# Another split of early expert weights, and router logits and ranks made batch by batch

### Which function is being tuned?

```python
def _L0_xattn_ref(c, q, w_cq, b_cq, w_c, b_c, w_q, b_q, W_l, b_l):
    cq = jnp.einsum('bcd,bqd,d->bcq', c, q, w_cq) + b_cq
    s = (c @ w_c + b_c)[:, :, None] + (q @ w_q + b_q)[:, None, :] + cq
    a = jax.nn.softmax(s, axis=2)
    c2q_att = jnp.einsum('bcq,bqd->bcd', a, q)
    b_att = jax.nn.softmax(jnp.max(s, axis=2), axis=1)
    q2c_att = jnp.einsum('bc,bcd->bd', b_att, c)[:, None, :]
    x = jnp.concatenate([c, c2q_att, c * c2q_att, c * q2c_att], axis=-1)
    return x @ W_l.T + b_l

def _L0_ffn_ref(x, W_gate, W_in, b_in, W_out, b_out):   # 8 experts, 2 per token
    gate_logits = jnp.einsum('bpd,de->bpe', x, W_gate)
    top_w, top_idx = jax.lax.top_k(gate_logits, K)
    top_w = jax.nn.softmax(top_w, axis=-1)
    combine = jnp.einsum('bpke,bpk->bpe', jax.nn.one_hot(top_idx, E, dtype=x.dtype), top_w)
    out = jnp.zeros_like(x)
    for e in range(E):
        h = jax.nn.gelu(jnp.einsum('bpd,dm->bpm', x, W_in[e]) + b_in[e], approximate=False)
        y = jnp.einsum('bpm,md->bpd', h, W_out[e]) + b_out[e]
        out = out + combine[..., e, None] * y
    return out

x = _layernorm(x + _L0_attn_ref(x, ...), axis=-1)
x = _layernorm(x + _L0_xattn_ref(x, ctx_1024, ...), axis=-1)
x = _layernorm(x + _L0_ffn_ref(x, ...), axis=-1)
...
```

### What does the change do?

In the attention Pool no longer splits weights. ScalarE casts the four parts of a turn between its copies of the transposed probabilities and the exponential of the second softmax, and DVE subtracts them at four places of its turn (`low`). The logits of batch i-1 are made by TensorE in turn i, behind the row of maxima, and DVE ranks them (`ranks`) behind the top's maximum; those of the last batch follow behind its norm. The loops of the stage are unrolled. The routing stage starts with the finished logits and picks, and its subtractions are 10 on Pool and 6 on DVE.

```diff
@@ two_way_attention
+        raw_high, raw_low = sig("raw_high", W_EACH), sig("raw_low", W_EACH)
...
+            sp.dma_start(wg[:, :, :], w["w_gate"]).then_inc(wg_loaded, 16)
...
         def _(pool):
-            def split(n):
-                high, low = part_columns(n)
-                part = raw[:, n % 4 * W_PART:(n % 4 + 1) * W_PART]
-                pool.wait_ge(raw_loaded[n % 4], n // 4 * 16 + 16)
-                pool.tensor_copy(m_early[:, high], part).then_inc(raw_high, 1)
-                pool.wait_ge(raw_high, n + 1)
-                pool.tensor_tensor(m_early[:, low], part, m_early[:, high], ALU.subtract).then_inc(raw_low, 1)
-
+            pool.memset(m["before"][:, :, :], 0.0).then_inc(before_made, 1)
...
             for i in range(B):
                 pool.tensor_copy(xb[:, :, :], k["xT"][:, :, batch_cols(i)]).then_inc(xb_ready.sem, 1)
-                for n in range(EARLY_PARTS // B):
-                    split(i * (EARLY_PARTS // B) + n)
                 norm.pool(pool, i)
...
+            def logits(i):
+                for t in range(TILES):
+                    for c in range(KD):
+                        at = LOGITS_AT + (i * TILES + t) * EXPERTS
+                        last = pe.matmul(bank[7][:, at:at + EXPERTS], k["xT"][:, c, (i * TILES + t) * P:(i * TILES + t + 1) * P], wg[:, c, :],
+                                         start=(c == 0), stop=(c == KD - 1))
+                last.then_inc(logits_done.sem, 1)
...
                 last.then_inc(v_row.sem, 1)
+                if i >= 1:
+                    logits(i - 1)
                 pe.wait_ge(loaded[half].sem, two * 16 + 16)
...
+            for i in range(B):
+                turn(i // 2, i % 2, i == B - 1)
+            norm.wait_finished(pe, B - 1, 0)
+            logits(B - 1)
...
                     act.copy(probs_t[:, qt, :], bank[4 + qt % 2][:, :]).then_inc(t_kept.sem, 1)
+                for n in range(W_EACH):
+                    act.wait_ge(raw_loaded[n], i * 16 + 16)
+                    act.copy(m_early[:, part_columns(i * W_EACH + n)[0]], raw[:, n * W_PART:(n + 1) * W_PART]).then_inc(raw_high.sem, 1)
                 act.wait_ge(top_kept.sem, top_kept.at(i, 1))
...
+            def ranks(i):
+                own_tiles = slice(i * TILES, (i + 1) * TILES)
+                wide = [P, TILES, EXPERTS, EXPERTS]
+                logit = m["logits"][:, own_tiles, :]
+                other, own = logit.unsqueeze(2).broadcast_to(wide), logit.unsqueeze(3).broadcast_to(wide)
+                rank = m["chosen"][:, own_tiles, :]
+                at = LOGITS_AT + i * TILES * EXPERTS
+                rank_chain.start(i)
+                dve.wait_ge(logits_done.sem, logits_done.at(i, 1))
+                rank_chain.link(dve.tensor_copy(logit, bank[7][:, at:at + TILES * EXPERTS].rearrange("p (t e) -> p t e", e=EXPERTS)))
+                rank_chain.do(dve.tensor_tensor(equal, other, own, ALU.is_equal))
+                rank_chain.link(dve.tensor_tensor(greater, other, own, ALU.is_gt))
+                dve.wait_ge(before_made, 2)
+                rank_chain.link(dve.tensor_tensor(equal, equal, m["before"][:, :, :].unsqueeze(1).broadcast_to(wide), ALU.mult))
+                rank_chain.link(dve.tensor_tensor(greater, greater, equal, ALU.add))
+                rank_chain.link(dve.tensor_reduce(rank, greater, AX.X, ALU.add))
+                for n in range(CHOICES):
+                    rank_chain.link(dve.tensor_scalar(m["pick"][n][:, own_tiles, :], rank, float(n), None, ALU.is_equal))
+                rank_chain.link(dve.tensor_tensor(rank, m["pick"][0][:, own_tiles, :], m["pick"][1][:, own_tiles, :], ALU.add))
+                rank_chain.end()
+
+            def low(i, n):
+                high, rest = part_columns(i * W_EACH + n)
+                dve.wait_ge(raw_high.sem, raw_high.at(i, n + 1))
+                dve.tensor_tensor(m_early[:, rest], raw[:, n * W_PART:(n + 1) * W_PART], m_early[:, high], ALU.subtract).then_inc(raw_low.sem, 1)
...
                 dve.tensor_reduce(neg_top[:, :], bank[6][0:1, :], AX.X, ALU.max, negate=True).then_inc(top_ready.sem, 1)
+                if i >= 1:
+                    ranks(i - 1)
...
+                    if c == 0:
+                        low(i, 0)
...
                     scores_left(i + 1)
+                low(i, 1)
                 for t in range(TILES):
                     dve.wait_ge(out_ready.sem, out_ready.at(i, t + 1))
                     norm.add_tile(dve, chain, i, t, bank[2 + t % 2][:, 0:D])
+                    if t < 2:
+                        low(i, 2 + t)
                 norm.vector_end(dve, chain, i)
...
+            ranks(B - 1)
@@ route
-POOL_PARTS = 13
+POOL_PARTS = 10
...
-            pe.wait_ge(wg_loaded, 16)
-            for t in range(ALL_TILES):
-                for c in range(KD):
-                    last = pe.matmul(bank[0][:, t * EXPERTS:(t + 1) * EXPERTS], k["xT"][:, c, t * P:(t + 1) * P], wg[:, c, :],
-                                     start=(c == 0), stop=(c == KD - 1))
-            last.then_inc(logits_done, 1)
-
-            pe.wait_ge(chosen_ready, 1)
-            pe.wait_ge(consts, 4)
+            pe.wait_ge(consts, 2)
...
-            dve.wait_ge(logits_done, 1)
-            chain.link(dve.tensor_copy(logits[:, :, :].rearrange("p t e -> p (t e)"), bank[0][:, 0:ALL_TILES * EXPERTS]))
...
-            chain.link(dve.tensor_tensor(above[:, :, :, :], other, own, ALU.is_equal))
-            dve.wait_ge(consts, 9)
-            chain.link(dve.tensor_tensor(above[:, :, :, :], above[:, :, :, :], before[:, :, :].unsqueeze(1).broadcast_to(wide), ALU.mult))
-            chain.link(dve.tensor_reduce(tmp[:, :, :], above[:, :, :, :], AX.X, ALU.add))
-            chain.link(dve.tensor_tensor(above[:, :, :, :], other, own, ALU.is_gt))
-            chain.link(dve.tensor_reduce(rank[:, :, :], above[:, :, :, :], AX.X, ALU.add))
-            chain.link(dve.tensor_tensor(rank[:, :, :], rank[:, :, :], tmp[:, :, :], ALU.add))
-            for n, pick in enumerate((first, second)):
-                chain.link(dve.tensor_scalar(pick[:, :, :], rank[:, :, :], float(n), None, ALU.is_equal))
-            dve.tensor_tensor(chosen[:, :, :], first[:, :, :], second[:, :, :], ALU.add).then_inc(chosen_ready, 1)
```

More of the change, by code:

```diff
@@ L985, in __init__ @@
         self.added = spare.take([P, 2, TILES, SEQ], F16)
-        self.q_scale = sb("q_scale", [P, SEQ])
+        after_seen = self.seen[:, :, :].rearrange("p t s -> p (t s)").bitcast(F32)
+        self.q_scale, self.scratch = after_seen[:, 0:SEQ], after_seen[:, SEQ:2 * SEQ]
         self.loaded = ctx.semaphore("k_loaded")
@@ L1025 @@
 W_ALL = W_IN + HC * D
+CHOICES = 2
+RANK_STEPS = 9
 W_PART = 1024
@@ L1052, in take, with two_way_attention @@
         return part.rearrange("p (a b c) -> p a b c", a=shape[1], b=shape[2])
-def two_way_attention(nc, k, w, moe, x_rows, ready_dram):
+def two_way_attention(nc, k, w, m, x_rows, ready_dram):
     with Stage(nc) as ctx:
@@ L1061, in sig @@
             return Signal(ctx, nc, f"x_{name}", per)
-        spare = Spare(moe[:, 0:(EXPERTS - W_EARLY) * 2 * W_ALL])
-        m_early = moe[:, (EXPERTS - W_EARLY) * 2 * W_ALL:EXPERTS * 2 * W_ALL]
+        spare = Spare(m["w"][:, 0:(EXPERTS - W_EARLY) * 2 * W_ALL])
+        m_early = m["w"][:, (EXPERTS - W_EARLY) * 2 * W_ALL:EXPERTS * 2 * W_ALL]
         xb = sb("xb", [P, KD, SEQ])
@@ L1104, in two_way_attention @@
         raw_loaded = [ctx.semaphore(f"x_raw_loaded{n}") for n in range(4)]
-        raw_high, raw_low = ctx.semaphore("x_raw_high"), ctx.semaphore("x_raw_low")
+        raw_high, raw_low = sig("raw_high", W_EACH), sig("raw_low", W_EACH)
+        wg_loaded, before_made = ctx.semaphore("x_wg_loaded"), ctx.semaphore("x_before_made")
+        logits_done = sig("logits_done", 1)
+        rank_chain = Chain(ctx, nc, "x_rank_chain", per=RANK_STEPS)
+        wg = sb("wg", [P, KD, EXPERTS])
+        pairs = TILES * EXPERTS * EXPERTS
+        greater = ready.scratch[:, 0:pairs].rearrange("p (t e f) -> p t e f", t=TILES, e=EXPERTS)
+        equal = ready.scratch[:, pairs:2 * pairs].rearrange("p (t e f) -> p t e f", t=TILES, e=EXPERTS)
+        LOGITS_AT = 64
         rows_stored = ctx.semaphore("x_rows_stored")
@@ L1118, in load_part @@
                 if n >= 4:
-                    sp.wait_ge(raw_low, n - 3)
+                    sp.wait_ge(raw_low.sem, n - 3)
                 part = slice(n % W_EACH * W_PART, (n % W_EACH + 1) * W_PART)
@@ L1141, in _ @@
         def _(pool):
-            def split(n):
-                high, low = part_columns(n)
-                part = raw[:, n % 4 * W_PART:(n % 4 + 1) * W_PART]
-                pool.wait_ge(raw_loaded[n % 4], n // 4 * 16 + 16)
-                pool.tensor_copy(m_early[:, high], part).then_inc(raw_high, 1)
-                pool.wait_ge(raw_high, n + 1)
-                pool.tensor_tensor(m_early[:, low], part, m_early[:, high], ALU.subtract).then_inc(raw_low, 1)
```

(103 more changed lines are left out.)

### Where does the old version spend its time?

How to read it: one execution, slowest core, us unless ns; L and a number is a source line. 1 busy time by engine, 2 the same in 40 slices (tenths; PEclk the granted TensorE clock), 3 DMA queues, 4 the chain that set the end, 5 groups by cost and what they waited for, 6 DMA issues and landing times. The chain is left out here.

```text
span 1748.5 us, 27935 instructions
## 1 busy us (share of the span) xinstructions
PE 1449.6 (83%) x9456; PEld 845.8 (48%) x9485; DVE 884.0 (51%) x2018; ACT 548.7 (31%) x1103; POOL 323.4 (18%) x278
## 2 busy tenths in 40 slices
PE   7679999598873499999944659989899969899997
PEld 4346565355543478787723531333333324444544
DVE  3544451354435545444477459666565143636453
ACT  1023336111123233333322220645464622222221
POOL 0020000062217244444075210000000010101000
PEclk9879989788985699999956775998899989999999
DMA  6975310331206244444042056140400040000000
GB/s 156 196 170 80 109 44 2 124 124 51 69 12 204 73 136 135 135 135 124 25 154 62 24 97 92 74 49 13 61 1 1 1 197 1 12 0 12 0 12 12
DMA packets 73794, 130.22 MB, mean 74 GB/s; under 512 B 8723, under 2 KB 53644, under 8 KB 72428
## 3 DMA queue, kind: packets, MB, share of 16 engines
q1 hardware_dynamic: 64556, 114.58, 25.2%
q0 software_dynamic: 3408, 9.31, 2.4%
q10 hardware_dynamic: 5744, 5.18, 0.9%
HBM read 93.93 MB, written 34.73 MB: 74 GB/s over the span
## 5 line engine op out<-in xcount | busy, mean ns | idle before, releaser
L2474 DVE CUSTOM_DVE_ANT_0 c_masked<-c_bank,c_masks 128x512 f32<-128x512 f32 x256 | 165.5, 689 | 70.9 <-PE c_bank L2350 70.1
L2450 ACT ACTIVATE c_probs<-c_score 128x512 f32<-128x512 f32 x256 | 145.6, 602 | 106.0 <-PE c_score L2379 99.3
L1665 PE MATMUL e_h<-e_xh,m_w 128*128 128x128 f16 x1248 | 147.0, 225 | 0.1
L1676 PE MATMUL e_y<-m_w,e_hh 128*128 x624 | 113.5, 281 | 17.2 <-issue 14.8
L1665 PE MATMUL e_h<-e_xl,m_w 128*128 128x128 f16 x624 | 126.5, 221 | 0.0
L1665 PEld LDWEIGHTS e_h<-e_xh,m_w 128*128 x1248 | 112.5, 97 | 20.7 <-issue 1.1
L2350 PE MATMUL c_bank<-c_ks,c_qs 65*128 65x512 f16 x256 | 112.9, 447 | 7.6 <-PEq L48 5.6
L2667 DVE CAST f_high<-f_hf 128x512 bf16<-128x512 f32 x96 | 44.5, 463 | 144.7 <-ACT f_hf L2648 143.6
L804 DVE TENSOR_REDUCE a_mx<-a_max 128x4 f16<-128x512 f32 (+2 forms) x192 | 79.4, 464 | 72.9 <-PE a_max L590 72.1
L1718 ACT ACTIVATE e_hf<-e_h,e_b_in 128x128 f32<-128x128 f32 x312 | 88.8, 368 | 83.5 <-PE e_h L1665 83.5
L2378 PE MATMUL c_score<-c_masks,ident 128*128 128x512 f16 x256 | 100.9, 394 | 7.7 <-DMA c_ks<-k_parts 7.0
(11 more groups left out here) (379 smaller groups left out, 2782.6 us busy)
## 6 DMA issues: line engine op xcount, KB each, us to landing
e_raw<-in_ffn_w SPq DMA_DIRECT2D x32, 352.0 KB, 4.1
m_w<-in_moe_w SPq DMA_DIRECT2D x16, 512.0 KB, 5.5
g_raw<-in_moe_w SPq DMA_DIRECT2D x16, 512.0 KB, 4.3
ffn_high<-e_raw_high SPq DMA_DIRECT2D x32, 176.0 KB, 1.8
ffn_low<-e_raw_low SPq DMA_DIRECT2D x32, 176.0 KB, 1.9
f_wl<-ffn_low SPq DMA_DIRECT2D x1, 5632.0 KB, 22.1
y_slots<-e_y ACTq DMA_DIRECT2D x39, 128.0 KB, 3.8
a_ks<-k_parts SPq DMA_DIRECT2D x16, 256.0 KB, 11.3
```

The lines of the kernel that those rows point to most:

```text
L1665: last = pe.matmul(hb[half * GROUPS + g][:, n * P:(n + 1) * P], weights(ws, base + (c * HID + hc * P), P), xs[:, half, c * P:(c + 1) * P], ...
L1676: last = pe.matmul(yb[half][:, 0:D], hs[:, half, hc * P:(hc + 1) * P], weights(ws, base + (W_IN + hc * D), D), start=(hc == 0 and hs is hh ...
L2450: act.activation(probs[:, n % 2, h, :], score[p % SCORE_BANKS][:, :], ACT.Exp).then_inc(exp_done.sem, 1)
L2474: dve.tensor_tensor_reduce(masked[:, u % 2, :], banks[u % MAX_BANKS][:, :], mask_q[:, t, :], 1.0, MASKED, ALU.add, ALU.max, mx[:, t, h:h + ...
```

### What were the times without the change?

| | before |
|---|---|
| median of 3 runs | 1748.85 us (1746.7 to 1751.07) |
| the profiled execution's own time | 1750.27 us |
| span of its profile | 1748.5 us, mean granted TensorE clock 0.88 |
| TensorE busy | 1449.6 us (83%) |
| DVE busy | 884.0 us (51%) |
| ScalarE busy | 548.7 us (31%) |
| Pool busy | 323.4 us (18%) |
| two-way attention: first scores to the last transposed x | about 338 to 524.4 us |
| routing: its first DVE operation to its last | 528.6 to 585.6 us |

### What did the forecast say?

The prediction took DVE operations stretching beside Pool's weight splits to lengthen attention and routing. Attention minus 15 plus 11 (net minus 4) and routing minus 11 us gave 1748.9 - 15 = 1734 us, range 1724 to 1745.

### What happened to the run time?

New time over old: 0.9898, so faster.

The changed kernel takes 1732.55 us (median of 4 runs, 1727.3 to 1735.17) beside 1749.96 us for the kernel before (1746.7 to 1752.11). The ratio is 0.9898, with a 95% interval from 0.9868 to 0.9929: 17 us, or 1.0%, faster. The profiled execution spans 1732.7 us.

The account below looks back on a forecast made before the run.

Parts of the forecast that it names:

- The total: Whole kernel: minus 15 us over attention and routing, from 1748.9 to 1734 us.
- net of minus 4 us: Attention: minus 15 us from removing Pool's splits, plus 11 us from the added logits, casts and subtractions fitting into waits.
- Pool's split in the attention: Attention: without Pool's splits DVE operations stay short, some 4.5 us for each of three turns, 2 us in turn 0: minus 15.
- the softmax's share: Attention turns: about 2.5 of 3.8 us come through, then TensorE's small products of 3.57 us become the next limit.
- The share behind the layer norm: Attention turns: norm operations shorten from 5.40 to 1.38 us; some 2 of 4 us come through as TensorE's scores end late.
- The logits and ranks within the attention: TensorE's path: 2 to 3.5 us of logits three times within turns, once at the end with last ranks: plus 11 us.
- ScalarE's casts and DVE's subtractions: Attention: the weight split's casts and subtractions, 1.2 us each, fit into waits.
- The routing: Routing stage: 31 us of logits and ranks go, remaining chain stretches under Pool's splits; end after 46 us, not 57: minus 11.
- The way to a slower time: Routing saves nothing, cold-clock logits cost more than the softmax gains: 1755 us; chance 0.04 of slower by over 0.3%.

Follow-up runs that it names:

- the split alone: Kernel before with early weights split by ScalarE and DVE instead of Pool and attention loops unrolled, logits and ranks left in the routing: 1728.49 us, ratio 0.9873.

### Why was the prediction right, and where a term was off?

The main cause of the gain is that Pool no longer does elementwise work beside DVE in the attention. With that half of the change alone the kernel took 1728.5 us (ratio 0.9873, 0.9824 to 0.9922), which is no more than with the whole change; with the whole change but useless casts and subtractions put on Pool at the same place the attention grew by 17.1 us and the kernel took 1748.4 us, as long as before. Moving the logits and ranks gains nothing by itself (1747.2 us, ratio 0.9986, 0.9956 to 1.0016), and neither does unrolling the loops (1749.5 us).

- The total. The forecast was 1734 us, the time is 1732.55 us. In the profiles the two stages together lost 18.6 us (244.6 to 226.0), where the sum said 15. That the total came so near is in part luck: the attention's gain was put 5 us too low and the cost of the logits in it 2 us too low, so that its net of minus 4 us came out as minus 7.4.
- Pool's split in the attention: forecast minus 15 us, measured minus 20.3 us with this half alone (186.35 to 166.04). The mechanism was right: four kinds of DVE operations (the probabilities' scale, the layer norm's, the product with x, the weights' sum) were busy 49.5 us in the attention before and 24.4 us after, although the same numbers are computed. The step that failed is the size of the softmax's share. The forecast let 2.5 of its 3.8 us through in each turn (one batch) but the first, since TensorE's small products at the turn's head, at 3.57 us, would become the next limit. With the split alone TensorE's stretch from these small products to its product of the context with the probabilities became 4.3, 3.2 and 4.0 us shorter in turns 1 to 3. The small products took 1.95 us, because the 3.57 us had been run at half clock: in windows over these products alone the granted clock was 0.50 before and 1.00 after. The share behind the layer norm was right, 2.0 us in each of three turns, but the sum has it four times, though the last turn's norm was short already before (1.38 us). Left out were the collisions with the products with x and the weights' sums, 2.3 us in turn 0. The mean granted clock in the attention rose from 0.87 to 0.94.
- The logits and ranks within the attention: forecast plus 11 us, measured plus 12.9 us (166.04 to 178.94 between the kernel with the split alone and the whole change). The forecast is 2 us for each of four batches and 3 for the last ranks. Turns 1 and 3 grew by 1.8 and 1.4 us and the end behind the last norm by 3.8 us, less than that; turn 2 grew by 5.9 us, since there the logits (3.58 us instead of 1.95) and the work around them ran at half clock.
- ScalarE's casts and DVE's subtractions fit into waits, as forecast: the stretch of a turn in which the subtractions stand and the casts run, from TensorE's product of the context with the probabilities to the next scores, takes 24.28 us with them, and 24.28 us in turn 2 before, where Pool was idle in it.
- The routing: forecast minus 11 us, measured minus 11.15 us (58.24 to 47.09), and for the reason given. The logits and ranks took 31.2 us off its head. DVE's remaining chain grew from 20.5 to 35.1 us, because it now runs beside Pool's subtractions, and what follows it from 5.0 to 10.5 us, with six parts on DVE instead of three and the last two waiting for loads and casts. With those Pool subtractions replaced by second casts on ScalarE the chain took 17.4 us and the kernel 1720.6 us, 12 us less. So of the 31 us taken off the head 20 did not arrive, and 11.2 of these went into this collision; in that kernel DVE then waits 8.3 us for casts.
- The way to a slower time, every short DVE operation of the routing waiting for a whole Pool subtraction, came true in part: from 527.8 us on most of them took 2 us. But the first 4.7 us of the chain ran before Pool's first subtraction, and the two reductions beside Pool's subtractions did not stretch (0.29 us).

What stays open is why TensorE's clock stayed at half for 12 us in turn 2 (below).

### What carries over to other kernels?

So a chain of short DVE operations is the worst neighbour for long Pool instructions; give such work to ScalarE, or to DVE in its own waits, before moving anything else. When a chain is moved out of a stage, look at what the rest of the chain will then run beside: here 31 us were taken away and 11 us arrived. Measure a change of two halves by halves: here the split's move alone gave the whole gain.

### What did the runs show of the hardware that was not expected?

In turn 2 of the changed kernel the granted clock of TensorE was 0.50 (1.2 GHz) for about 12 us in which it was busy nearly all the time; the product of the context with the probabilities, which takes 3.70 us elsewhere, took 5.81. Windows of TensorE in the changed kernel (length, busy us and instructions, granted clock, DMA share, GB/s):

```profile
428.00:431.00 3.00, 2.62 (x19) 0.90 0.74 195
431.00:434.00 3.00, 2.81 (x13) 0.50 0.48 154
434.00:437.00 3.00, 3.00 (x15) 0.50 0.00 0
437.00:440.00 3.00, 3.00 (x15) 0.50 0.00 0
440.00:443.00 3.00, 3.00 (x4) 0.50 0.00 0
443.00:446.00 3.00, 3.00 (x8) 0.83 0.00 0
```

The same turn of the kernel without Pool in the routing, whose attention is the same code, shows it too, with 5.0 of 5.0 us busy at 0.50:

```profile
428.00:433.00 5.00, 5.00 (x24) 0.50 0.00 0
433.00:438.00 5.00, 5.00 (x13) 0.50 0.00 0
```

With the split alone the same stretch of turn 2 was at 0.74 and then at full clock:

```profile
424.60:429.60 5.00, 5.00 (x20) 0.74 0.00 0
429.60:434.60 5.00, 5.00 (x14) 1.00 0.00 0
```

In turn 1 of the changed kernel the clock fell too, to 0.60 between 391.0 and 393.3 us, but was back at 1.00 from there on. Ahead of the fall in turn 2 TensorE had waited in short gaps for DVE (2.62 of 3.00 us busy); within it ran the transposes of the probabilities, products of 8 and 128 columns and, from 439.7 us on, those of 512 columns, under which the clock rose again. Why it stayed low so long was not tried. The logits alone do not decide it: with the logits moved and the split left on Pool those in turn 2 took 1.95 us and those in turn 1 3.58, and with useless work on Pool 1.95 us in all three turns. It costs turn 2 some 4 us against turn 1 (46.7 and 42.4 us).
